# Graph layers on one core: the GCN self-term added by TensorE and ScalarE in two layers, and GpSimd's program unrolled

### What is the reference?

```python
# attention over edges, per destination
logits = leaky_relu(w_k[src] + w_q[dst] + w_e)
attn = softmax of logits over the edges of one dst
x1 = layernorm(x + (segment_sum(hn[src] * attn, dst) + bias + x))
# three GCN layers, edges plus one self loop per node
for W, b in ((W0, b0), (W1, b1), (W2, b2)):
    xw = h @ W
    norm = dis[row] * ew * dis[col]
    h = relu(segment_sum(xw[row] * norm[:, None], col) + b)
out = layernorm(x1 + h)
```

### Which lines change?

GpSimd's passes are written out without loops, and each indirect DMA reads its index column straight from the index tile: the staging tiles and the copies into them go. In layers 0 and 1 the self term is no longer added by VectorE: ScalarE copies the scan's result to `PR` in the layout wanted, and TensorE adds `XD` by a second product with the identity into the same PSUM region. `PR` as stored has then no self term, and the seam adds it (`yrow`). In layer 2 VectorE adds as before. In all three layers the pieces of a chunk's work are set between single dense blocks, and the last products and the rows of a chunk come one chunk later than before. The order of loads and stores changes with them.

```diff
 (GpSimd)
+            def gather(table, buf, index, k, landed):
+                for t in range(C):
+                    at = k * C + t
+                    nc.gpsimd.indirect_dma_start(out=buf[:, k % R4, t, :], out_offset=None, in_=table,
+                                                 in_offset=bass.IndirectOffsetOnAxis(ap=index[:, at:at + 1], axis=0)).then_inc(landed[k % R4], 16)
...
-                chunks(row_i, ready, lambda k, b, j: gather(tab_dram[l], GX, b, l_ld[b]), l_ld,
-                       landed0=(l + 1) * NB4 * 16 * C)
+                for k in range(CH):
+                    if k >= R4:
                         pool.wait_ge(S["l_gfree"], k + (CH * l - R4 + 1))
+                        take_turn()
+                    gather(tab_dram[l], GX, row_i, k, l_ld)
 (TensorE)
+                        if l == 2:
+                            last = tr(part, PR[:, b, pair, :].rearrange("p t f -> p (t f)"), ident[:, :])
+                            continue
+                        mm(part, lhsT=PR[:, b, pair, :].rearrange("p t f -> p (t f)"), rhs=ident[:, :], start=True, stop=False)
+                        last = mm(part, lhsT=XD[:, b, pair, :].rearrange("p t f -> p (t f)"), rhs=ident[:, :], start=False, stop=True)
...
+                        k, ticks = j * R4 + b, BEFORE[b] if blocks else ()
+                        if not isinstance(k, int) or 1 <= k <= LAST:
+                            other_products(k - 1, (b - 1) % 2)
                         if isinstance(k, int) and k == CH - 1:
                             chain_out(2 + l, SL)
-                        gcn(k, b % 2, j * 2 + b // 2)
+                        first_pairs(k, b % 2, j * 2 + b // 2)
+                        for s in ticks[:2]:
+                            dense(j + 1, s)
+                        other_pairs(k, b % 2)
+                        for s in ticks[2:]:
+                            dense(j + 1, s)
+                        if not blocks:
+                            other_products(k, b % 2)
 (ScalarE)
+                    if l < 2:
+                        act.wait_ge(S["l_scan"], at + 1)
+                        since(S["l_tr"], (at - 1) * 2)
+                        act.wait_ge(l_out[0][b], l * HALF + half * 16)
+                        fn(PR[:, b].rearrange("p t f -> p f t"), SS[:, b, 0:D, 1:C1], ACT.Copy).then_inc(S["l_pre"], 1)
...
+                        sums_and_flags(k, b % 2, j * 2 + b // 2)
+                        for s in ticks[:1]:
+                            dense(l, j + 1, s)
+                        evict(k, b % 2, 0)
+                        for s in ticks[1:3]:
+                            dense(l, j + 1, s)
+                        evict(k, b % 2, 1)
+                        for s in ticks[3:]:
+                            dense(l, j + 1, s)
 (VectorE)
+                    if l == 2:
+                        dve.wait_ge(l_in[b2], l * 2 * HALF + (half + 1) * 16)
+                        dve.wait_ge(l_out[0][b2], l * HALF + half * 16)
+                        dve.wait_ge(S["l_tr"], (at - 1) * 2)
+                        tt(PR[:, b2], SS[:, b2, 0:D, 1:C1].rearrange("p f t -> p t f"), XD[:, b2], ALU.add).then_inc(S["l_pre"], 1)
...
+                        for s in ticks[:1]:
+                            dense(l, j + 1, s)
+                        if not isinstance(k, int) or 1 <= k <= LAST:
+                            rows_of(k - 1, (b - 1) % R4, j - (1 if b == 0 else 0))
+                        for s in ticks[1:2]:
+                            dense(l, j + 1, s)
                         if not isinstance(k, int) or k + 1 < CH:
                             sums(k + 1, (b + 1) % R4, j + (1 if b == R4 - 1 else 0))
+                        for s in ticks[2:]:
+                            dense(l, j + 1, s)
...
+                    if l < 2:
+                        do(tt(su[:, :], yrow[:, :], SL[:, 2 * P:2 * P + D], ALU.add))
+                        dve.wait_ge(S["s_row"], 48 + 16 * l)
+                        tt(su[:, :], prow[:, :], su[:, :], ALU.add).then_inc(S["s_mid"], 1)
```

More of the change, by code:

```diff
@@ L33 @@
 C = 14
-TX = T + 2 * C
 CH = T // C
@@ L37 @@
 NB4 = CH // R4
+LAST = CH - R4
 SW = D + H
@@ L138, in build @@
         ident = sb("ident", [P, P])
-        src_i, dst_i = sb("src_i", [P, TX], I32), sb("dst_i", [P, TX], I32)
+        src_i, dst_i = sb("src_i", [P, T], I32), sb("dst_i", [P, T], I32)
         ew = sb("ew", [P, T])
@@ L145, in build @@
         tmpT, onehot = sb("tmpT", [P, T]), sb("onehot", [P, T])
-        out_i, row_i = (sb(n, [P, TX], I32) for n in ("out_i", "row_i"))
+        out_i, row_i = (sb(n, [P, T], I32) for n in ("out_i", "row_i"))
         n_le, n_lt2, n_heads = onehot, first, isend
@@ L174, in build @@
         b0c, b1c, b2c = (sb(n, [P, 1]) for n in ("b0c", "b1c", "b2c"))
-        ix, ix2 = sb("ix", [P, R4, C], I32), sb("ix2", [P, R4, C], I32)
-        PAIR = 2 * C
         G = sb("G", [P, R4, C, D])
@@ L263, in build @@
             c_tr c_ev c_m3 c_h3 c_o c_u c_sq c_var c_sd c_O
-            idx_staged out_idx_staged turn
+            turn
             g_xc g_trx g_trd g_tre g_ev g_lg g_val g_z g_de g_ex g_ab g_hsfree g_S
@@ L460, in load @@
                     if free is not None:
-                        need(S["l_pre"], CH * l + free)
                         if l < 2:
                             need(S["l_tr"], (k + (CH * l - 1)) * 2)
+                        else:
+                            need(S["l_pre"], CH * l + free)
                     sp.dma_start(XD[:, b], tab_slots(l, k)).then_inc(l_in[b], 16)
@@ L474, in store_rows @@
                     sp.dma_start(tab_slots(l + 1, k) if l < 2 else slots(u_dram, k), Y0[:, b]).then_inc(l_out[1][b], 16)
-                def store(k, b):
-                    store_sums(k, b)
-                    store_rows(k, b)
                 def block_loads(m, j, s, first=False):
@@ L520, in four @@
                         if not isinstance(k, int) or k + 2 < CH:
+                            store_sums(k, b % 2)
+                        if not isinstance(k, int) or 1 <= k <= LAST:
+                            store_rows(k - 1, (b - 1) % 2)
+                        if not isinstance(k, int) or k + 2 < CH:
                             load(k + 2, b % 2, free=k + 1)
-                        if not isinstance(k, int) or k + 2 < CH:
-                            store(k, b % 2)
+                        if not blocks and k + 2 < CH:
+                            store_rows(k, b % 2)
                 load(0, 0)
@@ L583, in take_turn @@
                 nc.gpsimd.sem_inc(S["turn"], 1)
[L585 to L621, removed]
-                    take_turn()
-                stage(0, 0, source)
-                turns(pool, NB4, four, peel=peel)
-                staged[0] += CH // 2 + 1
@@ L640, in _ @@
+            for k in range(CH):
+                if k >= R4:
+                    pool.wait_ge(xg_st[k % R4], (k // R4) * 16)
+                    take_turn()
+                gather(x, GX, dst_i, k, xg_ld)
             pool.wait_ge(S["a_tr"], BLOCKS)
-            def gat_ready(k, b, j):
-                if not (isinstance(j, int) and j == 0):
+            take_turn()
+            for k in range(CH):
+                if k >= R4:
                     pool.wait_ge(S["g_xc"], k - R4 + 1)
                     take_turn()
-            chunks(src_i, gat_ready, lambda k, b, j: gather(x, G, b, g_ld[b]), g_ld, prior=xg_ld)
+                gather(x, G, src_i, k, g_ld)
@@ L663, in _, with scatter_chunk @@
             pool.wait_ge(S["s_stored"], 32)
[L665 to L669, removed]
+            def scatter_chunk(k):
                 pool.wait_ge(S["f_o"], k + 1)
@@ L672, in scatter_chunk @@
                 for t in range(C):
[L673 to L685, removed]
+                    at = k * C + t
+                    nc.gpsimd.indirect_dma_start(out=out, out_offset=bass.IndirectOffsetOnAxis(ap=out_i[:, at:at + 1], axis=0),
+                                                 in_=OB[:, k % R4, t, :], in_offset=None,
+                                                 bounds_check=N - 1, oob_is_err=False).then_inc(o_st[k % R4], 16)
             pool.wait_ge(S["rows_ready"], 1)
@@ L696, in _ @@
                     pool.wait_ge(x1_st[b], (l + 1) * RINGS)
-                def ready(k, b, j):
-                    if not (isinstance(j, int) and j == 0):
+                for k in range(CH):
+                    if k >= R4:
                         pool.wait_ge(S["l_gfree"], k + (CH * l - R4 + 1))
-                chunks(row_i, ready, lambda k, b, j: gather(tab_dram[l], GX, b, l_ld[b]), l_ld,
-                       landed0=(l + 1) * NB4 * 16 * C)
+                        take_turn()
+                    gather(tab_dram[l], GX, row_i, k, l_ld)
                 if l < 2:
@@ L711, in _ @@
                     pool.wait_ge(S["s_stored"], 48 + 16 * l)
-            stage_out(0, 0)
             for b in range(RING):
                 pool.wait_ge(x1_st[b], 4 * RINGS)
```

(72 more changed lines are left out.)

### Where does the old version spend its time?

How to read it: one execution, slowest core, us unless ns; L and a number is a source line. 1 busy time by engine, 2 the same in 40 slices (tenths; PEclk the granted TensorE clock), 3 DMA queues, 4 the chain that set the end, 5 groups by cost and what they waited for, 6 DMA issues and landing times.

```text
span 3168.1 us, 43102 instructions
## 1 busy us (share of the span) xinstructions
PE 1755.0 (55%) x10633; PEld 1503.6 (47%) x10633; DVE 1943.9 (61%) x3528; ACT 1188.7 (38%) x2741; POOL 2367.2 (75%) x2458
## 2 busy tenths in 40 slices
PE   3666666787888556666567566647676662000000
PEld 2566565777777445555355455525555452000000
DVE  6877786888889544544444454437887776633430
ACT  2666665555555433333133333315554441100000
POOL 6777777777776577777667777757777777777777
PEclk9999998666666777777587777759988985555555
DMA  4777774454454666566366656538888774322210
GB/s 140 226 218 215 210 223 143 145 156 157 149 163 140 212 199 200 193 210 197 117 222 215 199 187 211 184 119 265 272 263 262 234 223 141 101 66 67 78 55 19
DMA packets 291967, 554.26 MB, mean 175 GB/s; under 512 B 65759, under 2 KB 74205, under 8 KB 291838
## 3 DMA queue, kind: packets, MB, share of 16 engines
q1 hardware_dynamic: 216254, 478.05, 43.6%
q0 software_dynamic: 75584, 74.78, 11.7%
HBM read 309.38 MB, written 245.87 MB: 175 GB/s over the span
## 4 chain that ended last, share of the span: by engine, by line
POOL 53%; issue 23%; DMA 8%; ACT 5%; DVE 5%; PE 2%; DVEq 1%; POOLq 1%; SPq 0%; ACTq 0%
POOL GX L629 32%; POOL out_rows L673 11%; POOL G L629 9%; DMA GX<-tab_dram,ix 6%; ACT junk_a L1033 4%; DMA G<-in_x,ix 2%; DVE junk_d L1404 2%; ACT DH L1015 1%; DVE HB L1373 1%; PE ps L852 1%; DVEq L1404 0%; POOL ix L591 0%; POOLq L673 0%; DVE B L1605 0%; PE ps L870 0%
## 5 line engine op out<-in xcount | busy, mean ns | idle before, releaser
L629 POOL DMA_INDIRECT GX<-tab_dram,ix x1176 | 1187.0, 1009 | 354.1 <-issue 340.4
L673 POOL DMA_INDIRECT out_rows<-G,ix x392 | 385.7, 984 | 118.4 <-issue 118.4
L629 POOL DMA_INDIRECT G<-in_x,ix x392 | 382.9, 977 | 118.0 <-issue 114.8
L629 POOL DMA_INDIRECT GX<-in_x,ix x392 | 380.6, 971 | 118.1 <-issue 114.4
L751 PE MATMUL ps<-ident,G 128*128 128x128 f32 x1564 | 264.6, 297 | 49.6 <-DMA G<-tab_dram 30.9
L1603 DVE COPY B<-SS 128x64 f32<-128x64 f32 x84 | 20.3, 242 | 423.1 <-DMA GX<-tab_dram,ix 423.1
L1133 ACT ACTIVATE rows_sb<-DH 128x512 f32<-128x512 f32 x196 | 122.0, 623 | 349.9 <-DVE DH L1561 349.9
L751 PEld LDWEIGHTS ps<-ident,G 128*128 128x128 f32 x1564 | 200.0, 154 | 57.3 <-issue 53.4
L1561 DVE TENSOR_TENSOR DH<-ps,b_bc 128x512 f32<-128x512 f32 x196 | 130.2, 684 | 149.2 <-PE ps L938 149.2
L938 PE MATMUL ps<-W0b,TS 128*128 128x128 f32 (+1 forms) x782 | 131.6, 323 | 150.0 <-DVE DH L1561 150.0
L1033 ACT ACTIVATE junk_a<-ps,slotf 128x196 bf16<-128x196 f32 x392 | 160.7, 422 | 138.7 <-DVE isend L1405 138.7
(11 more groups left out here) (294 smaller groups left out, 4743.9 us busy)
## 6 DMA issues: line engine op xcount, KB each, us to landing
tab_dram<-rows_sb SPq DMA_DIRECT2D x291, 256.0 KB
G<-tab_dram SPq DMA_DIRECT2D x291, 256.0 KB
tab_dram<-Y SPq DMA_DIRECT2D x84, 448.0 KB, 2.7
IN<-tab_dram SPq DMA_DIRECT2D x84, 448.0 KB
pre_dram<-PR SPq DMA_DIRECT2D x84, 448.0 KB, 5.8
IN<-srcT_dram SPq DMA_DIRECT2D x98, 256.0 KB, 4.3
G<-in_x SPq DMA_DIRECT2D x97, 256.0 KB
rows_sb<-tab_dram SPq DMA_DIRECT2D x97, 256.0 KB, 5.6
```

Of the source, the lines that this page charges most:

```text
L629: nc.gpsimd.indirect_dma_start(out=buf[:, b, t, :], out_offset=None, in_=table, in_offset=bass.IndirectOffsetOnAxis(ap=ix[:, b, t:t + 1], ...
L673: nc.gpsimd.indirect_dma_start(out=out, out_offset=bass.IndirectOffsetOnAxis(ap=ix2[:, b, t:t + 1], axis=0), in_=OB[:, b, t, :], in_offset ...
```

### How long did it take before?

| | us |
|---|---|
| median of 3 runs | 3171.22 (3168.98 to 3173.59) |
| profiled execution, its own time | 3169.84 |
| its span | 3168.1 |
| GpSimd (POOL) busy | 2367.2 (75%) |
| VectorE (DVE) busy | 1943.9 (61%) |
| TensorE (PE) matmul / weight load busy | 1755.0 (55%) / 1503.6 (47%) |
| ScalarE (ACT) busy | 1188.7 (38%) |

### What happened to the run time?

New time over old: 0.9854, so faster.

The changed kernel takes 3127.4 us (median of 4 runs, 3123.78 to 3131.45) against 3172.4 us before on the same chip: a ratio of 0.9854, interval 0.9839 to 0.9869. That is 45 us faster, where 11 us were forecast, and it lies outside the range that was given (3140 to 3178 us).

What follows compares the result with a forecast made beforehand. The prediction took GpSimd's queue of gathers and scatters to bound the kernel. From 3171 us it took 8 for index copies and 6 for pass heads, added 4 for seams: 3161, predicted as 3160 us, range 3140 to 3178.

Steps and rivals of the forecast that it cites:

- GpSimd's queue sets the pace: Whole kernel: 2352 one-column gathers and scatters at 1.25 to 1.31 us each, six passes of 392, make nearly the whole span.
- all but a few per cent: Whole kernel: the share of the chain that ended last claimed to run through GpSimd's queue.
- The addition lies off the path except in the last chunk of layers 0 and 1: GCN addition: only there do the 23 us between two passes hang on it.
- an unknown that other traffic might move: Layer gathers: average 1.01 us where most take 0.94, 80 us in all that may shrink or grow.
- Copies and loops, 14 us: GpSimd's queue: about 85 index copies save 8 us, copy and wait at six pass heads 6 us; no time at loop branches.
- The seams, 4 us more for the new products: Between passes after layers 0 and 1: 7 more TensorE products, 2.4 us; estimated 2 us more a seam.
- The way to a slower kernel: TensorE falls behind in two layers, holding VectorE and gather buffers: 15 us more each, 3190 us; slower given 0.13.

### Why was the prediction wrong?

**The main cause.** The kernel is 45 us faster, and 39 us of that come from one thing: VectorE's addition of two SBUF tensors, `PR = SS + XD`, no longer runs beside GpSimd's gathers in two of the three layers. A gather that starts during such an addition is held until it ends and finishes 0.77 us later, 1.2 to 2.4 us long instead of 0.94. One gather per chunk was hit, 27 in a layer, 22.6 and 23.4 us of lengthening in the two layers. With the addition put back alone the changed kernel took 3166.5 instead of 3127.4 us. With a useless addition of the same size it took 3176.7 us when both inputs lay in SBUF and 3129.4 us when one lay in PSUM.

The Trainium skill, "SBUF — State Buffer", section "Who interferes with whom", says that a VectorE instruction with two SBUF inputs contends with a GpSimd instruction that reads SBUF, and in the same list that `tensor_tensor` was not seen to stall a DMA, since the making of descriptors was inferred to need the write side alone. The first sentence fits this trace: the gather reads its indices from SBUF, and in layers 0 and 1 of the kernel before, all 54 gathers that started in the addition were held. The second does not hold for these indirect DMAs; the measurement decides.

**GpSimd's queue sets the pace: right for the kernel before and for layers 0 and 1, where the gain is; wrong for layer 2 of the changed kernel.** In the kernel before its six passes and the seams take all but 60 us of the span, and its gaps are 0.30 us of issue. The forecast's "all but a few per cent" of the chain that ended last was too strong: the page has 53% POOL, 23% issue and 8% DMA. In the changed kernel the chain leaves GpSimd's queue for the whole of layer 2, as told with the results and again below.

**The addition lies off the path except in the last chunk of layers 0 and 1: the step that failed.** By waits it was off the path: no gather waited on a semaphore for it. It was on the path through the length of the gathers. The prediction had the evidence in its hands, since it named gathers of 1.01 us on average where most take 0.94, 80 us in all, and left it as an unknown that other traffic might move. The long gathers of the three layers make up 76 of these 80 us. It did not ask what ran on the other engines at the moment of a long gather. VectorE's timeline beside GpSimd's, 1624 to 1630 us, answers it: an addition from 1626.46 to 1628.14, and a gather of 2.10 us that starts at 1626.81. The sum lacked a term of -39 us by the medians of the runs, -46 us by the lengths of the gathers.

**Copies and loops, 14 us: close, in part by luck.** The forecast gave 8 us to the index copies between gathers and 6 us to the copy and wait at the heads of the passes. With only GpSimd's program written out the kernel took 3155.7 against 3171.6 us, 16 us. In the two profiles the time between gathers fell by 7 us over the six passes and the heads by about 3, not 6. Most of the rest is in the long gathers of the pass by source, lengthened by 7.2 us in place of 11.8; the kernel with the addition put back has no loops either, and there it is 11.8 us again. The issue gap stayed 0.30 us, so a loop's branch cost next to nothing.

**The seams, 4 us more for the new products: too much.** They went from 23.0 and 23.4 to 22.7 and 22.9 us. The copy and its wait at the head of a pass have left them, about 1 us each, so the added work cost some 0.6 us a seam and not 2. These are the lines of GpSimd's timeline in the changed kernel:

```profile
1542.11 0.94 POOL L587 DMA_INDIRECT GX<-tab_dram,row_i  x1 [0.30 <-issue]
1555.99 0.94 POOL L635 DMA_INDIRECT prow<-pre_dram,seam_i  x1 [12.94 <-DMA pre_dram<-PR]
1563.23 0.99 POOL L652 DMA_INDIRECT tab_dram<-yrow,seam_i  x1 [6.30 <-DMA tab_dram<-Y]
1565.66 0.97 POOL L587 DMA_INDIRECT GX<-tab_dram,row_i  x1 [1.44 <-DMA tab_dram<-yrow,seam_i]
```

**What the sum did not see: layer 2 changes its bottleneck, and 13 us are given back.** In the changed kernel the first scatter waits 8.4 us (the trace puts it to issue; the program waits there for the rows). Behind the first 14 scatters GpSimd then waits 6.9 us for the store that the carried row is read from; in the kernel before that wait was 0.2 us. In GpSimd's timeline of the changed kernel, and then the carried row's gather in the kernel before:

```profile
2592.80 0.95 POOL L587 DMA_INDIRECT GX<-tab_dram,row_i  x1 [0.30 <-issue]
2602.15 1.02 POOL L627 DMA_INDIRECT out_rows<-G,out_i  x1 [8.40 <-issue]
...
2627.37 0.99 POOL L635 DMA_INDIRECT prow<-pre_dram,seam_i  x1 [6.93 <-DMA pre_dram<-PR]
```

```profile
2673.17 1.00 POOL L691 DMA_INDIRECT prow<-pre_dram,seam_i  x1 [0.16 <-issue]
```

In VectorE's, what the first scatter's rows come out of (`UU`, normalised):

```profile
2590.05 1.67 DVE L1578 TENSOR_TENSOR PR<-SS,IN 128x896 f32<-128x896 f32 x1
2591.64 1.08 DVE L1589 TENSOR_TENSOR Y<-ps,dis 128x896 f32<-128x896 f32 x1
2592.64 1.08 DVE L1552 TENSOR_TENSOR ps<-UU,ps 128x896 f32<-128x896 f32 x1
```

Here the final arithmetic of the first chunk begins 1 us before the gathers end; before, it began at 2629.47, 23.6 us before the last gather's end. VectorE is behind because in the new order it waits longer for TensorE in layer 2, and the chain that ended last runs through these two engines there and not through GpSimd. From VectorE's waits (us in total, times, longest) between 2150 and 2612 us of the kernel before, then between 2100 and 2584 us of the changed one:

```profile
DVE rows_sb L1577 <- PE ps L961: 56.4, 49, 2.7
```

```profile
DVE rows_sb L1540 <- PE ps L908: 114.8, 43, 5.5
```

That the order does this, and not the addition's move, follows from two kernels that both have the addition on VectorE and no loops. With the old order GpSimd waits 0.3 us ahead of the scatters and the time is 3155.7 us; with the new order it waits 18.3 us and the time is 3166.5 us. VectorE's wait for TensorE in layer 2 is 54.6 us in the first and 114.3 us in the second, and the chain passes mostly through GpSimd's queue there in the first and not at all in the second. So the order by itself costs 11 us (the runs of the second spread over 12 us). Its scatters are 6 us and the wait 18 us longer, and its layer 2 gathers are 13 us shorter (508.9 against 522.2 us).

**The way to a slower kernel, TensorE falling behind in layers 0 and 1 and holding the gathers: it did not happen there.** The forecast had added 67 us a pass to TensorE's work, for 7 products more a chunk. TensorE is busier, 364 us in a window of 480 in layer 1 against 314 before, and the gathers never waited for it. That 50 us lie near the 67 is luck: there are 21 matmuls more a chunk and not 7 (2388 against 1795 in the window), while the mean granted clock of the stretch was 0.87 against 0.75, and products that are the same in both kernels took less (`W1b`, 782 matmuls: 285 against 318 ns each). Where TensorE does hold the others up is layer 2, whose products did not change, by the new order (above). The two windows of layer 1:

```profile
1570.00:2050.00 480.00, 364.05 (x2388) 322.94 (x2389) 198.27 (x205) 200.11 (x330) 362.94 (x385) 0.87 0.65 209
```

```profile
1600.00:2080.00 480.00, 313.88 (x1795) 261.64 (x1794) 233.35 (x226) 159.14 (x298) 370.25 (x380) 0.75 0.62 202
```

(The first is the changed kernel, the second the kernel before; columns are length, PE, PEld, DVE, ACT and POOL busy, granted clock, DMA share, GB/s.)

By single steps the measured total is: loops and copies -16 us, the new order +11 us, the addition moved off VectorE -39 us; the runs of one kernel spread over 3 to 13 us. Between the kernels with and without the addition on VectorE the medians differ by 39 us, the two profiled executions by 45.5 us and their gather passes of layers 0 and 1 by 44 us; the profiled execution of the changed kernel was the fastest of its four, and that of the kernel with the addition put back the slowest of its ten. Layer 2's pass, whose code is the same in both, took 508.9 and 515.5 us there, and the wait ahead of the scatters 18.3 and 8.4 us: what the gathers gain there is waited for behind them, since other engines set the pace in that layer. What makes the pass itself vary was not tried.

### What carries over to other kernels?

When one queue sets the pace, look at the spread of its instructions' lengths and not only at its waits: take the long ones and read every other engine at those instants. Where GpSimd's indirect DMAs are the bottleneck, keep VectorE operations with two SBUF inputs away from them; give one input from PSUM or hand the work to TensorE or ScalarE. Here one such operation of 1.7 us per chunk cost 0.8 us of the critical queue each time. The two-input form is what these runs tested, and it may not be the only one: in the pass by destination of the kernel before, 19 of the 30 long gathers start inside `HB<-IN,heads_c`, which reads one large tensor from SBUF. And look at every stage after the change: here the order that came with it made TensorE and VectorE the bottleneck of layer 2, and gave back 11 us.

### What did the runs show of the hardware?

- An indirect DMA that starts inside a VectorE `tensor_tensor` of two SBUF inputs ended 0.76 to 0.79 us after the addition's end (54 of 54 in layers 0 and 1 before, 54 of 55 with the addition put back; 0.81 to 0.84 us, 54 of 57, behind the extra addition). The four exceptions started within 0.04 us of the addition's start. One that was already under way when the addition began kept its 0.94 us, and the additions that began beside one were no longer than the others (1.69 and 1.68 us on average in the kernel before).
- With the second input in PSUM, the same operation at the same length of 1.7 us held no gather at all: the longest beside it took 0.95 us.
- A copy of 128x28 indices on GpSimd between two gathers cost the queue about 0.1 us, not its length of 0.22 us, since the gap behind it shrank from 0.30 to 0.16 us.
